# Block-diagonal key tile of an attention kernel: written by six DMA copies instead of six masked VectorE products

**Profiler page.** How to read it: one execution, slowest core, us unless ns; L and a number is a source line. 1 busy time by engine, 2 the same in 40 slices (tenths; PEclk the granted TensorE clock), 3 DMA queues, 4 the chain that set the end, 5 groups by cost and what they waited for, 6 DMA issues and landing times. The chain is left out here.

```text
span 225.6 us, 5735 instructions
## 1 busy us (share of the span) xinstructions
PE 213.1 (94%) x2303; PEld 193.2 (86%) x2303; DVE 152.2 (67%) x381; ACT 118.1 (52%) x253; POOL 32.4 (14%) x34
## 2 busy tenths in 40 slices
PE   6999999589989999999999999999999999799994
PEld 2577899588788899999999999999999988689894
DVE  1210576864979877877787778777877877866634
ACT  2102005625154971597159715961696398277670
POOL 9110022621212001200120012001200100101000
PEclk9999999958999999999999999999999999999999
DMA  5995501935452221432230023002300122010001
GB/s 175 350 419 250 209 7 21 322 120 57 155 82 87 49 26 38 124 71 19 75 35 1 3 73 32 4 3 77 28 4 3 38 50 23 0 38 3 3 35 52
DMA packets 34658, 17.81 MB, mean 79 GB/s; under 512 B 27716, under 2 KB 32200, under 8 KB 34504
## 3 DMA queue, kind: packets, MB, share of 16 engines
q1 hardware_dynamic: 34256, 17.38, 28.1%
q10 hardware_dynamic: 376, 0.07, 0.2%
HBM read 14.17 MB, written 3.27 MB: 77 GB/s over the span
## 5 line engine op out<-in xcount | busy, mean ns | idle before, releaser
L1093 POOL TENSOR_TENSOR rstd<-ve,mhalf 128x2 f32<-128x2 f32 (+1 forms) x18 | 12.6, 701 | 166.4 <-DVE ve L837 166.4
L269 PE MATMUL d<-wf,x_s 128*128 128x192 f32 x168 | 30.1, 331 | 0.3 <-DVE wf L912 0.3
L944 DVE TENSOR_TENSOR gl_lo<-pinv_s,gl_hi 128x512 fp32r<-128x512 f32 (+1 forms) x26 | 17.7, 681 | 17.6 <-ACT gl_hi L696 17.6
L269 PEld LDWEIGHTS d<-wf,x_s 128*128 128x128 f32 x168 | 27.0, 190 | 1.4 <-issue 0.8
L269 PE MATMUL d<-xT,win_hi 128*128 128x256 f32 x138 | 26.2, 286 | 0.0
L680 ACT ACTIVATE xs<-xn 128x384 fp32r<-128x384 f32 (+1 forms) x18 | 9.1, 505 | 31.9 <-DVE xn L843 31.9
L884 DVE TENSOR_SCALAR kbd<-kT,mask_s 96x544 f32<-96x544 f32 x48 | 23.2, 548 | 0.9 <-ACT kT L654 0.9
L269 PE MATMUL d<-w_s,gl_hi 128*128 128x384 f32 x90 | 21.4, 353 | 0.1
L269 PEld LDWEIGHTS d<-xT,win_hi 128*128 128x128 f32 x138 | 20.1, 188 | 1.3 <-ACT xT L676 0.3
L269 PE MATMUL d<-xT,wqkv_hi 128*96 128x256 f32 (+1 forms) x90 | 20.0, 303 | 1.0 <-ACT xT L676 1.0
L692 ACT ACTIVATE pinv_s<-d,bin_s 128x256 f32<-128x256 f32 x46 | 19.0, 465 | 1.1 <-PE d L269 1.0
(11 more groups left out here) (143 smaller groups left out, 437.8 us busy)
## 6 DMA issues: line engine op xcount, KB each, us to landing
x_s<-xt SPq DMA_DIRECT2D x8, 768.0 KB, 6.4
wt_s<-wt SPq DMA_DIRECT2D x8, 288.0 KB, 5.0
v_dram<-wt_s SPq DMA_DIRECT2D x8, 192.0 KB, 2.1
vbd<-v_dram SPq DMA_DIRECT2D x96, 16.0 KB, 2.0
out_p<-wt_s SPq DMA_DIRECT2D x8, 192.0 KB, 1.9
wt_s<-win SPq DMA_DIRECT2D x1, 1152.0 KB, 5.0
pinv_s<-pinvt SPq DMA_DIRECT2D x8, 128.0 KB, 5.6
wqkv_raw<-wqkv SPq DMA_DIRECT2D x1, 864.0 KB, 8.8
```

Of the source, the lines that this page charges most:

```text
L269: return pe.matmul(out, lhsT, rhs, start=start, stop=stop)
L944: dve.tensor_tensor(gl[1][:, at, cols], gl_raw[:, n % 2, 0:k * w].rearrange("p (c n) -> p c n", c=k), gl[0][:, at, cols].bitcast(F32), ALU ...
L1093: pool.tensor_tensor(rstd[:, ln, at:at + n], ve[:, ln, at:at + n], mhalf[:, 0:n], ALU.pow).then_inc(pool_rstd, 1)
```

**Timings so far.**

- time, median of 2 runs: 227.31 us (227.15 to 227.47)
- the profiled execution's own time: 227.37 us
- its span: 225.6 us
- PE busy: 213.1 us (94%)
- DVE busy: 152.2 us (67%)
- ACT busy: 118.1 us (52%)
- `masks`, L884, on DVE: 48 products, 23.2 us
- `x_s` loads: 8 of 768 KB, median 6.4 us from issue to landing
- `vbd` loads: 96 of 16 KB, median 2.0 us from issue to landing
- `v_dram` stores: 8 of 192 KB, median 2.1 us from issue to landing
- granted TensorE clock, 46 to 52 us: 0.50
- granted TensorE clock, 60 to 180 us: 1.00

**Task.**

```python
w = einsum('po,eco->ecp', pinv, proj_weight)            # fold the patch resize into the weights
h = concat([cls_tok, einsum('bcipjq,ecpq->bije', patches(x), w) + proj_bias])
q, k, v = heads(layernorm(h) @ w_qkv + b_qkv)
h = h + softmax(q @ k.T / sqrt(16)) @ v @ w_out + b_out
h = h + gelu(layernorm(h) @ in_weight.T + in_bias) @ out_weight
```

**Patch.**

`kbd` is cleared once, at the start, on VectorE. `masks` is gone; in its place SyncE's queue issues six copies from `kT` to the diagonal blocks of `kbd`, one for each head, in `place_k`. In the loop, `place_v` now stands first in the queue's iteration, the store of the output and the load of the input behind it, and `place_k` last. `place_k(0)` stands ahead of `place_v(0)`. Whoever waited for `dve_k` waits for the six transfers.

```diff
+            def place_k(g):
+
+                sp.wait_ge(act_qk, 2 * g + 1)
+                if g >= 1:
+                    sp.wait_ge(pe_s, STEPS * g)
+                else:
+                    sp.wait_ge(dve_init, 2)
+                for h in range(HH):
+                    at = slice(h * DK, (h + 1) * DK)
+                    sp.dma_start(kbd[at, :, :, h * NT:(h + 1) * NT].rearrange("p a b t -> p (a b) t"),
+                                 kT[at].rearrange("p a (b t) -> p (a b) t", t=NT)).then_inc(k_in[g % 2], 16)
...
             load_x(3)
             load_x(4)
+            place_k(0)
             place_v(0)
             for i in range(G + 2):
+                if i + 1 < G:
+                    place_v(i + 1)
                 if i >= 2:
                     sp.wait_ge(dve_out, TILES * (i - 1))
                     sp.dma_start(out_p[i - 2], os_[:, i % 2]).then_inc(out_done[i % 2], 16)
                 if i + 5 < G:
                     load_x(i + 5)
                 if i + 1 < G:
-                    place_v(i + 1)
+                    place_k(i + 1)
...
             def scores(s):
                 g = s // STEPS
-                pe.wait_ge(dve_k, g + 1)
+                pe.wait_ge(k_in[g % 2], 16 * HH * (g // 2 + 1))
...
                 if f == 1 and g >= 1:
-                    act.wait_ge(dve_k, g)
+                    act.wait_ge(k_in[(g - 1) % 2], 16 * HH * ((g - 1) // 2 + 1))
...
-            def masks(g):
-                dve.wait_ge(act_qk, 2 * g + 1)
-                if g >= 1:
-                    dve.wait_ge(pe_s, STEPS * g)
-                for h in range(HH):
-                    ins = dve.tensor_scalar(
-                        kbd[:, :, :, h * NT:(h + 1) * NT].rearrange("p a b t -> p (a b) t"),
-                        kT[:].rearrange("p a (b t) -> p (a b) t", t=NT), mask_s[:, h:h + 1], None, ALU.mult)
-                ins.then_inc(dve_k, 1)
...
+            dve.memset(kbd[:].rearrange("p a b e -> p (a b e)"), 0.0)
```

More of the change, by code:

```diff
@@ L164, in vit_tower @@
         v_in = [sem("v_in0"), sem("v_in1")]
+        k_in = [sem("k_in0"), sem("k_in1")]
         v_stored, vcls_stored, vcls_in = map(sem, ("v_stored", "vcls_stored", "vcls_in"))
@@ L176, in vit_tower @@
         act_cls_x, act_cls_hi = map(sem, ("act_cls_x", "act_cls_hi"))
-        dve_fold, dve_h, dve_xn, dve_lo, dve_k, dve_val, dve_sub, dve_cx, dve_h2, dve_xn2, dve_lo2, dve_out = map(sem, (
-            "dve_fold", "dve_h", "dve_xn", "dve_lo", "dve_k", "dve_val", "dve_sub", "dve_cx", "dve_h2", "dve_xn2",
+        dve_fold, dve_h, dve_xn, dve_lo, dve_val, dve_sub, dve_cx, dve_h2, dve_xn2, dve_lo2, dve_out = map(sem, (
+            "dve_fold", "dve_h", "dve_xn", "dve_lo", "dve_val", "dve_sub", "dve_cx", "dve_h2", "dve_xn2",
             "dve_lo2", "dve_out"))
@@ L975, in _ @@
             values(0)
-            masks(0)
             norm_stats_1(2)
@@ L989, in _ @@
                     context(s0, summed)
-                    masks(p)
                     summed = softmax_sum(s1)
@@ L1038, in _ @@
                     values(p)
-                if prj:
-                    masks(p)
                 if i == G - 1:
```

**After the run.** The edit cost 21.5% of the run time.

The changed kernel takes 277.89 us (median; 274.48 to 284.93), against 227.31 us for the kernel before. Executions of one and the same kernel fall into a fast and a slow group, some 4 us apart for the kernel before (226.7 to 227.9 and 230.9 to 231.6 us beside the experiments), and the ratio of the fast ones of both kernels is 1.2146, with a 95% interval of 1.2064 to 1.2228: slower by 21%. The prediction was 261 us, with a range of 247 to 274; the measured time lies above it.

The account below looks back on a forecast made before the run. The prediction took TensorE, busy 94% of the span, as the bound: 227.3 + 30 (late keys) + 6 (lower clock) - 2 (VectorE's relief) = 261 us, 8 times in 10 between 247 and 274.

Parts of the forecast that it names:

- The direction and the mechanism: In SyncE's queue, keys stand behind twelve value transfers and early input loads, so scores wait: +30 us; slower by over 2%: 0.97.
- groups one, two, three and eight: At the first score products of these groups, keys land late by 3, 7, 10 and 6 us.
- the others: Groups four to seven: values early, keys some 5 us ahead of the scores; 0 to 2 us each, +4 in all.
- The prediction's rival: In the queue, key transfers overtake loads and every key tile is there in time: near 226 us; within 2%: 0.02.
- the price of the copies: Six key transfers per group issue in 2.7 us at 0.45 us each and land 2 us later.
- the clock: On TensorE, three longer stalls may each cost 2 to 3 us through a lower granted clock: +6 us.
- VectorE's relief: Taking 23.2 us of masked copies from VectorE, busy 67% and mostly off the path, gains 1 to 2 us.
- the 768 KB input load ahead of the copies was the main delay: Rival for loads behind keys: long waits of groups one to three fall by more than half, under 255 us; no chance given.
- the value transfers delay the keys: For half the value transfers: issue ahead of keys delays them 0.45 us each; some 12 us less waiting, 262 to 267 us.
- the copies are slow wherever they stand: Rival for keys first: 48 slow key transfers keep waits over 30 us and time over 260 us; no chance given.

**Why the kernel became slower, and what the prediction missed.**

**The main cause.** The key copies were moved off VectorE, which was 67% busy and had time, into a queue that issues in order, behind transfers that wait for something later. TensorE was busy 94% of the span and stops until the keys have landed. It waited for them once before, 2.2 us, and eight times after, 44.7 us. With the key copies moved to the front of the queue's iteration, and nothing else changed, the kernel took 240.88 us instead of 277.89 us. With the clearing of the tile and the new order of the queue, but with the copies still made by VectorE, it took 227.65 us beside 227.5 us. So the copies make the whole loss, and their place in the queue about 37 of some 50 us.

**The direction and the mechanism were right.** The prediction said that the keys would stand behind twelve value loads and, in the early groups, an input load, and that in the order of the queue groups one, two, three and eight would wait long and the others little. It gave 3, 7, 10 and 6 us for those, and 4 us for the other four together. The trace has 4.1 us (6.3 less the 2.2 of before), 9.2, 12.3 and 8.2 us, and 8.5 us for the others, 42.5 us in all where the prediction had 30. The clearest row is group three: its keys were complete at 87.75 us, and its copies were issued from 103.10 us. The prediction's rival, that the keys overtake the loads and are there whenever the scores want them, for 226 us, fell: all eight groups waited.

**The step that failed: the price of the copies.** The prediction had them issue in 2.7 us, at the 0.45 us of a value load, and land 2 us later, 4.7 us in all. Six copies were issued in 3.96 to 4.54 us with no load just ahead of them, and in up to 6.67 us behind an input load, and the median from issue to landing was 2.9 us. From the first issue to the scores went 6.0 us at best (181.35 to 187.35 us), 9.0 us at worst (44.62 to 53.61 us). That is 1.3 us or more for each of eight groups, and makes, as an estimate, some 10 us of the 12.5 us by which the growth of the waits (44.7 - 2.2) exceeds the 30 us of the prediction. Counted from the end of the value loads' issue the scores started 6.9 us later in group eight, where the prediction had 5.2, and 7.7 us later in group three, where it had 6. The size of a value load was taken for it, though a copy moves 34 KB in runs of 68 bytes and a value load 16 KB in runs of 64. With three copies for a group instead of six the waits fell to 32.1 us and the time to 265.14 us, so that this price is on the path.

Of the remaining 2 us most is in group two. Its value loads were issued by 69.9 us, 66.4 without the 3.5 us by which this execution was late from its first stage on, where the prediction had 64: the twelve loads of groups one and two took 7.4 and 6.2 us to issue, and not 5.7. The prediction also had its keys land at 71 us for scores that want them at 65, which is 6 us and not the 7 that it wrote.

The Trainium skill, page "DMA: Bandwidth & Descriptors", section "Rules for kernel authors", says that transfers under 64 KB are mostly overhead and should be merged into larger ones. The trace agrees: the 204 KB of keys, in six transfers, took 6.0 us or more from the first issue to the scores, and an input load of 768 KB, in one, a median of 6.8 us.

**A second term too small: the clock.** The prediction gave 6 us more for TensorE's lower clock behind three stalls. Five waits of 4.3 to 12.3 us were each followed by a stretch of 6 us at a granted clock of 0.50, 0.50, 0.60, 0.74 and 0.50, that is 1.2 GHz for half of it or more. By (1 - clock) x 6 us, an estimate, that is 13 us, where the one such stretch behind the scores' wait before (0.50) cost 3 us: 10 us. TensorE's busy time says the same: it grew by 13.2 us (226.3 - 213.1), of which some 3.5 us belong to slow products in the execution's first stage, before any key was copied. Behind waits of 1.2 to 1.5 us the granted clock stayed at 1.00 over the next 6 us. The length of the wait alone does not tell how long the clock stays low: behind the 9.2 us of group two it did so for 9.7 us, with TensorE busy all the time, and behind the 4.3 us of group four for 3.4 us. The Trainium skill, page "TensorE: Matmul & The Clock Gate", section "HAM oscillation — how this bites in real kernels", describes waits for transfers after which the next products start at the slow clock; these windows agree.

**The sum.** The profiled span grew by 53.3 us (278.9 - 225.6). 42.5 us are waits for keys and 10 us clock; 3.5 us are the late first stage of that execution, which is not laid to the change; against that, the other waits of TensorE got 2 us shorter, from 6.6 to 4.7 us. This makes 54 us. The prediction's 1 to 2 us for VectorE's relief fit that: VectorE was busy 15 us less, and next to nothing of it reached the end, because TensorE hardly waited for VectorE.

**What the rivals came to.** That the 768 KB input load ahead of the copies was the main delay fell: with the loads behind the copies the key waits were still 35.9 us, and the time 276.85 us, no clear gain. That the value transfers delay the keys held: with six value loads for a group instead of twelve the waits fell to 27.2 us and the time to 254.88 us. The idea that the copies are slow wherever they stand holds in part: with the keys first, TensorE still waited 9.9 us for keys, of which 6.2 us in the first group, whose copies stood behind two input loads, and 5.9 us for values, and the kernel stayed 11 to 13 us slower than before (its two shortest executions 237.41 and 239.16 us, its median 240.88, against 227.5 us). How much of that other queues or larger transfers would take away was not tried.

**What to carry to other kernels.**

Before work moves from an engine to a transfer, read the time from when its input is complete to when its reader needs it: here 5.6 us in the middle groups (`kT` complete at 117.5 us, scores at 123.1 us before the change), which VectorE met with 2.55 us of products and six copies of 6.0 us or more could not: with the keys first in the queue, TensorE still waited 0.6 to 1.2 us for them in each of groups four to seven. In a queue that issues in order, a transfer is as late as the latest thing that those ahead of it wait for, so order it by when the inputs are complete, iteration by iteration, and look at the first and last iterations, where that order is another. And time taken from an engine that the bottleneck hardly waits for is worth nothing.

**What was not expected of the hardware.**

- The issue of small copies slows down close behind a large load: six key copies took 3.96 to 4.54 us to issue with none just ahead and 4.83, 5.02, 6.54 and 6.67 us behind input loads; single issues reached 2.7 us, against a median of 0.63 us. With the loads moved behind the copies, the same four groups took 3.95, 3.96, 4.75 and 4.07 us.
- The Trainium skill, page "DMA: Bandwidth & Descriptors", section "Issuing engines are not separate DMA queues", says that the issue on the sequencer is usually small beside the transfer itself. Here it wasn't: 3.96 of the 6.0 us from first issue to use were issue. The measurement decides.
- Small copies right behind a large load were done about 1 us after the load, in three groups alike: with three copies for a group instead of six, the scores started 6.6, 6.9 and 6.8 us after the issue of the input load ahead, and the loads landed after 5.4, 5.9 and 6.2 us. Three copies fewer gained 2.2, 0.7 and 2.1 us of waiting there, and 2.1 us in group eight, which has no load ahead.
- The lower clock came behind a wait of only 2.2 us: in the kernel before, TensorE waited 1.0 us ahead of 42.3 us and 2.2 us ahead of 45.9 us, and its granted clock was 0.50 from 46 to 52 us. Behind waits of 1.2 to 1.5 us it stayed at 1.00.
